# A four-layer graph network: layer 3's join in split halves, head by head, with banks and buffers re-shared

## What was changed

The join is split. W_out is held as w5_h and w5_l in fp32r. As each head's ELU ends, ScalarE copies it to c_hT_h in fp32r, GpSimd subtracts to c_hT_l, and PE adds the head's part of the product, 24 fp32r matmuls into two banks of the join's own (bk_h2). The 16 fp32 matmuls of the join at once go. To free the banks, stream a's mix and output move from bk_ao to bk_at, its keys' product from bk_at to bk_as, and stream c's scores from bk_cs to bk_ct, with new waits on what held each bank. In stream c the probabilities now overwrite the scores, the ELU has one buffer for each of its two steps, and a_res takes the place of a_x. The raw weights land in other buffers at the start, and the load of layer 3's weights waits for three more signals. Every row of TABLE has new places; of those the mixes and the join are shown.

```diff
     "c": [
...
-        ("mix", 0, 451, 432, 448, None, None),
-        ("mix", 1, 502, 439, 502, None, None),
-        ("mix", 2, 507, 444, 507, None, None),
-        ("mix", 3, 512, 450, 512, None, None),
-        ("join", 0, 518, 458, 519, 500, None),
+        ("mix", 0, 432, 428, 452, None, None),
+        ("mix", 1, 439, 435, 501, None, None),
+        ("mix", 2, 445, 439, 507, None, None),
+        ("mix", 3, 448, 444, 510, None, None),
+        ("el", 0, None, None, 455, 416, None),
+        ("el", 1, None, None, 506, 420, None),
+        ("el", 2, None, None, 509, 423, None),
+        ("el", 3, None, None, 513, 426, None),
+        ("join", 0, 442, None, None, None, None),
+        ("join", 1, 450, None, None, None, None),
+        ("join", 2, 453, None, None, None, None),
+        ("join", 3, 457, None, None, None, None),
+        ("h2", 0, None, 452, 519, 501, None),
...
-        bk_at, bk_as, bk_ao = bank("bk_at"), bank("bk_as"), bank("bk_ao")
+        bk_at, bk_as = bank("bk_at"), bank("bk_as")
         bk_b = bank("bk_b")
-        bk_cs, bk_ct, bk_cm = bank("bk_cs"), bank("bk_ct"), bank("bk_cm")
+        bk_ct, bk_cm = bank("bk_ct"), bank("bk_cm")
+        bk_h2 = [bank("bk_h2_0"), bank("bk_h2_1")]
         bk_d = bank("bk_d")
...
-        w5 = sb("w5", [P, HC, D + 2])
+        w5_h, w5_l = sb("w5_h", [P, HC, D + 2], F32R), sb("w5_l", [P, HC, D + 2], F32R)
+        u5 = sb("u5", [P, HC, 2])
...
-        c_s, c_p, c_e = (sb(n, [P, 2, 2, 256]) for n in ("c_s", "c_p", "c_e"))
+        c_s = sb("c_s", [P, 2, 2, 256])
+        c_p = c_s
+        c_e, c_el = sb("c_e", [P, 2, 256]), sb("c_el", [P, 2, 256])
...
-        c_hT = sb("c_hT", [P, HC, 256])
+        c_hT_h, c_hT_l = (sb(n, [P, 2, DC, 256], F32R) for n in ("c_hT_h", "c_hT_l"))
...
-        w_raw = (c_e[:, 0], c_e[:, 1], c_nf[:, 0])
-        w3_raw = (c_s[:, 0], c_s[:, 1], c_p[:, 0], c_p[:, 1])
+        scratch, bor, b1r = c_pT5[:, 0, :], c_pT5[:, 1, :], c_e5[:, 0, :]
+        bv_wide = b_nf[:, :, 0:P]
+        u2_diag = [b_nf[:, :, t * P:(t + 1) * P] for t in range(2)]
+        w_raw = (a_s[:, 0], a_s[:, 1], a_p[:, 0])
         w1_raw = (c_out[:], x3[:])
-        u3_raw = c_h2[:, :, 0:P]
+        w3_raw = (c_s[:, 0], c_s[:, 1], c_e[:], c_el[:])
...
                         sp.wait_ge(k_stacked.sem, k_stacked.at(0))
+                        sp.wait_ge(u2_set.sem, 1)
+                        sp.wait_ge(w1_low_set.sem, 1)
+                        sp.wait_ge(adjT_set.sem, 1)
...
             def ak(g, _):
-                pe.wait_ge(xT_low_set.sem, xT_low_set.at(g))
-                pe.wait_ge(pT_set.sem, pT_set.at(g, -1))
-                split_product(bk_at, (wk_h, wk_l), (a_xT_h, a_xT_l)).then_inc(k_in.sem, 1)
+                pe.wait_ge(ql_set.sem, ql_set.at(g))
+                split_product(bk_as, (wk_h, wk_l), (a_xT_h, a_xT_l)).then_inc(k_in.sem, 1)
 
             def av(g, _):
-                pe.wait_ge(ql_set.sem, ql_set.at(g))
+                pe.wait_ge(kl_set.sem, kl_set.at(g))
                 split_product(bk_as, (a_xT_h, a_xT_l), (wv_h, wv_l)).then_inc(v_in.sem, 1)
 
...
             def a_turn(g, h):
-                if h > 0:
+                if h == 0:
+                    pe.wait_ge(n0.in_ready.sem, n0.in_ready.at(g, -1))
+                elif h % HG == 0:
+                    pe.wait_ge(oT_set.sem, oT_set.at(g, h // HG - 1))
+                else:
                     pe.wait_ge(pT_set.sem, pT_set.at(g, h - 1))
                 pe.wait_ge(pn_set.sem, pn_set.at(g, h))
...
-                        last = pe.matmul(bk_ao[j * DH:(j + 1) * DH, c, :], a_v[:, k, h * DH:(h + 1) * DH],
+                        last = pe.matmul(bk_at[j * DH:(j + 1) * DH, c, :], a_v[:, k, h * DH:(h + 1) * DH],
...
             def cx(g, _):
                 pe.wait_ge(n2.done.sem, n2.done.at(g))
-                pe.wait_ge(cs_set.sem, cs_set.at(g, -1))
-                turn(bk_cs, x3).then_inc(cxT_in.sem, 1)
+                pe.wait_ge(cpT_set.sem, cpT_set.at(g, -1))
+                turn(bk_ct, x3).then_inc(cxT_in.sem, 1)
...
 
             def c_scores(g, h):
                 if h == 0:
-                    pe.wait_ge(rows_set.sem, rows_set.at(g))
-                pe.wait_ge(cs_set.sem, cs_set.at(g, h - 1))
-                pe.matmul(bk_cs[:, 0, :], row_of[:, h, :], c_rows[:], start=True, stop=True).then_inc(cs_in.sem, 1)
+                    pe.wait_ge(cf_set.sem, cf_set.at(g))
+                elif h == 1:
+                    pe.wait_ge(cs_set.sem, cs_set.at(g, 0))
+                else:
+                    pe.wait_ge(cpT_set.sem, cpT_set.at(g, h - 2))
+                pe.matmul(bk_ct[:, 0, :], row_of[:, h, :], c_rows[:], start=True, stop=True).then_inc(cs_in.sem, 1)
 
             def c_turn(g, h):
-                if h > 0:
+                if h < H3 - 1:
+                    pe.wait_ge(cs_set.sem, cs_set.at(g, h + 1))
+                else:
                     pe.wait_ge(cpT_set.sem, cpT_set.at(g, h - 1))
                 pe.wait_ge(cpn_set.sem, cpn_set.at(g, h))
                 turn(bk_ct, c_p[:, h % 2]).then_inc(cpT_in.sem, 1)
...
-            def c_join(g, _):
-                pe.wait_ge(ch_set.sem, ch_set.at(g))
-                pe.wait_ge(n3.in_ready.sem, n3.in_ready.at(g, -1))
-                for m, dst in enumerate((bk_d, bk_cm)):
+            def c_join(g, h):
+
+                if h == 0:
+                    pe.wait_ge(h2a_set.sem, h2a_set.at(g, -1))
+                    pe.wait_ge(h2b_set.sem, h2b_set.at(g, -1))
+                pe.wait_ge(hT_set.sem, hT_set.at(g, h))
+                parts = [(k, a, b) for k in range(DC) for a, b in ((c_hT_h, w5_h), (c_hT_h, w5_l), (c_hT_l, w5_h))]
+                for m, dst in enumerate(bk_h2):
                     flat = dst[:, :, :].rearrange("p a b -> p (a b)")[:, 0:D + 2]
-                    for k in range(HC):
-                        last = pe.matmul(flat, c_hT[:, k, m * P:(m + 1) * P], w5[:, k, :],
-                                         start=(k == 0), stop=(k == HC - 1))
+                    for n, (k, a, b) in enumerate(parts):
+                        last = pe.matmul(flat, a[:, h % 2, k, m * P:(m + 1) * P], b[:, h * DC + k, :],
+                                         start=(h == 0 and n == 0), stop=(h == H3 - 1 and n == len(parts) - 1))
                 last.then_inc(h2_in.sem, 1)
 
             def d_scores(g, _):
                 pe.wait_ge(d5_set.sem, d5_set.at(g))
+                pe.wait_ge(n3.in_ready.sem, n3.in_ready.at(g, -1))
                 spread(bk_d[:, 0, :], c_diag5).then_inc(s5_in.sem, 1)
...
-            def a_out(g, _):
-                copy(a_oT[:], bk_ao[:], o_in, o_in.at(g), oT_set)
+            def a_mix(g, c):
+                act.wait_ge(ao_in.sem, ao_in.at(g, -1))
+                copy(a_oT[:, c, :], bk_at[:, c, :], o_in, o_in.at(g, c), oT_set)
...
                 act.wait_ge(cm_in.sem, cm_in.at(g, h))
-                act.activation(c_e[:, 0], bk_cm[:], ACT.Relu, scale=-1.0).then_inc(cr_set.sem, 1)
+                act.wait_ge(ch_set.sem, ch_set.at(g, h - 1))
+                act.activation(c_e[:], bk_cm[:], ACT.Relu, scale=-1.0).then_inc(cr_set.sem, 1)
                 act.wait_ge(cr_set.sem, cr_set.at(g, h))
-                act.activation(c_e[:, 1], c_e[:, 0], ACT.Exp, scale=-1.0).then_inc(ce_set.sem, 1)
+                act.activation(c_e[:], c_e[:], ACT.Exp, scale=-1.0).then_inc(ce_set.sem, 1)
+
+            def c_el_(g, h):
+
+                act.wait_ge(h2_in.sem, h2_in.at(g, h - 2))
+                copy(c_hT_h[:, h % 2], c_el[:], ch_set, ch_set.at(g, h), hT_high_set)
 
             def w3_high():
                 act.wait_ge(c_loaded.sem, LOADED["c"])
                 for h in range(H3):
                     last = act.activation(w3_h[:, :, h, :], w3_raw[h], ACT.Copy)
                 last.then_inc(w3_high_set.sem, 1)
-
-            def c_join(g, _):
+                for h in range(H3):
+                    last = act.activation(w5_h[:, h * DC:(h + 1) * DC, 0:D], w5_raw[h], ACT.Copy)
+                last.then_inc(w3_high_set.sem, 1)
+
+            def c_h2_(g, _):
                 act.wait_ge(h2_in.sem, h2_in.at(g))
-                act.activation(c_h2[:, 1, :], bk_cm[:, :, :].rearrange("p a b -> p (a b)")[:, 0:D + 2],
...
                 i = h % 2
-                gat_scores((cs_in, cs_in.at(g, h)), (cnf_set, cnf_set.at(g, h)), bk_cs[:, 0, :], c_nf[:, i], c_s[:, i],
+                dve.wait_ge(cpT_in.sem, cpT_in.at(g, h - 2))
+                gat_scores((cs_in, cs_in.at(g, h)), (cnf_set, cnf_set.at(g, h)), bk_ct[:, 0, :], c_nf[:, i], c_s[:, i],
                            c_min[:, i], c_nm[:, i], SLOPE3, cs_set, cs_set.at(g, h), cnm_set)
...
             def c_mix_(g, h):
                 dve.wait_ge(ce_set.sem, ce_set.at(g, h))
-                dve.scalar_tensor_tensor(c_hT[:, h * DC:(h + 1) * DC, :], c_e[:, 1], -1.0, bk_cm[:], ALU.add, ALU.max)\
+                dve.wait_ge(hT_set.sem, hT_set.at(g, h - 1))
```

(177 more changed lines are left out.)

62 lines of the change are left out of this document (27 added, 35 removed).

## The computation

```python
x = layernorm(x + L0(x, adj))   # stream a: masked attention, 8 heads of 32
x = layernorm(x + L1(x, adj))   # stream b: deg * (x Wi + b) + adj (x Wj)
x = layernorm(x + L2(x, adj))   # stream b: one-head graph attention
x = layernorm(x + L3(x, adj))   # streams c and d

def gat_heads(x, adj, W, a):    # x [B,N,F], W [H,F,O], a [H,2O]
    Wh = einsum('bnf,hfo->bhno', x, W)
    e = leaky(f1[:, :, :, None] + f2[:, :, None, :])    # f = Wh . a
    attn = softmax(where(adj > 0, e, -1e9))
    return einsum('bhnm,bhmo->bhno', attn, Wh)

def L3(x, adj):
    h = elu(gat_heads(x, adj, W_heads, a_heads))        # 4 heads, stream c
    h = transpose(h, (0, 2, 1, 3)).reshape(B, N, 1024)
    out = elu(gat_heads(h, adj, W_out[None], a_out[None])[:, 0])   # stream d
    y = relu(out @ w1 + b1) @ w2 + b2 + out
    return layernorm(y) * gamma + beta
```

## Baseline

| | |
|---|---|
| median of 3 runs | 1812.53 us (1810.91 to 1814.99) |
| profiled execution, its own time | 1813.79 us |
| span of its profile | 1812.0 us |
| mean granted TensorE clock | 0.964 of full |
| PE busy | 1694.4 us (94%) |
| DVE busy | 1464.8 us (81%) |
| ACT busy | 1210.1 us (67%) |
| POOL busy | 976.8 us (54%) |
| PE's share of the chain that ended last | 88% |

### One profiled run, no edit

One profiled execution on the slowest core, in us unless ns is written; L12 is line 12 of the kernel. 1 busy time (PEld: TensorE's weight loads), 2 busy tenths in 40 slices (PEclk: granted clock), 3 DMA queues, 4 the chain that ended last, 5 costly groups with the idle time before them and its releaser, 6 DMA issues.

```text
span 1812.0 us, 39168 instructions
## 1 busy us (share of the span) xinstructions
PE 1694.4 (94%) x11024; PEld 1481.9 (82%) x11024; DVE 1464.8 (81%) x5056; ACT 1210.1 (67%) x3372; POOL 976.8 (54%) x1647
## 2 busy tenths in 40 slices
PE   5567999999999999999999999999999999999875
PEld 4445889888888889888888888888888888887763
DVE  4455788888888888888888888888888888888753
ACT  4434678777777778767777778777777778765541
POOL 2243466556655566556655566566655566554331
PEclk7678999999999999999999999999999999999987
DMA  6211111222111111222111112222111112100000
GB/s 212 53 47 45 39 47 46 52 52 52 44 39 39 44 48 47 52 52 52 43 39 39 41 48 50 52 52 52 42 39 41 41 46 52 47 13 7 7 7 12
DMA packets 69736, 82.97 MB, mean 46 GB/s; under 512 B 14784, under 2 KB 44864, under 8 KB 69568
## 3 DMA queue, kind: packets, MB, share of 16 engines
q1 hardware_dynamic: 69120, 81.72, 17.5%
q10 hardware_dynamic: 576, 0.79, 0.2%
HBM read 23.73 MB, written 8.39 MB: 18 GB/s over the span
## 4 chain that ended last, share of the span: by engine, by line
PE 88%; DVE 6%; ACT 2%; issue 2%; SPq 1%; POOL 1%; DMA 1%; DVEq 0%; POOLq 0%; ACTq 0%
PE bk_cm L468 10%; PE bk_cm L546 9%; PE bk_d L459 9%; PE bk_b L459 6%; PE bk_at L452 6%; PE bk_d L647 6%; PE bk_cm L647 6%; PE bk_as L468 5%; PE bk_b L546 5%; PE bk_as L509 4%; PE bk_ct L452 3%; PE bk_ao L527 3%; PE bk_ao L459 3%; PE bk_at L468 3%; PE bk_d L452 2%
## 5 line engine op out<-in xcount | busy, mean ns | idle before, releaser
L1276 POOL TENSOR_SCALAR a_p<-a_p,a_inv 128x256 f32<-128x256 f32 x512 | 283.8, 566 | 177.8 <-DVE a_inv L1038 177.7
L1024 DVE CUSTOM_DVE_ANT_0 a_s<-bk_as,neg 128x256 f32<-128x256 f32 x512 | 196.2, 420 | 135.1 <-PE bk_as L509 105.7
L762 ACT ACTIVATE a_p<-a_s,a_max 128x256 f32<-128x256 f32 x512 | 255.6, 503 | 31.9 <-DVE a_max L1024 23.5
L1276 POOL TENSOR_SCALAR c_p<-c_p,c_inv 128x256 f32<-128x256 f32 x256 | 132.1, 527 | 247.1 <-DVE c_inv L1144 247.1
L452 PE MATMUL bk_at<-ident,a_p 128*128 128x128 f32 x1024 | 159.5, 279 | 14.8 <-ACT a_pT L734 9.6
L734 ACT ACTIVATE a_pT<-bk_at 128x512 f32<-128x512 f32 x256 | 151.8, 593 | 30.6 <-PE bk_at L452 28.4
L1286 POOL TENSOR_SCALAR c_nf<-neg,c_f 128x256 f32<-128x256 f32 x256 | 137.6, 551 | 58.3 <-DVE c_f L1129 58.3
L734 ACT ACTIVATE x3T_h<-bk_cs 128x512 fp32r<-128x512 f32 x32 | 19.2, 599 | 222.7 <-PE bk_cs L452 222.7
L776 ACT ACTIVATE c_p<-c_s,c_nm 128x256 f32<-128x256 f32 x320 | 159.8, 506 | 4.1 <-DVE c_s L1092 4.1
L468 PE MATMUL bk_cm<-c_pT_h,wh_h 128*128 128x256 f32 x512 | 152.5, 298 | 7.2 <-DVE c_hT L1153 7.2
L509 PE MATMUL bk_as<-a_ks,a_qs 96*128 96x256 f32 x512 | 124.8, 327 | 35.9 <-DMA a_ks<-a_kl 13.5
(11 more groups left out here) (205 smaller groups left out, 5564.5 us busy)
## 6 DMA issues: line engine op xcount, KB each, us to landing
a_qs<-a_qh SPq DMA_DIRECT2D x256, 64.0 KB, 2.0
a_ks<-a_kh SPq DMA_DIRECT2D x248, 64.0 KB, 2.0
a_xT<-in_xT_dram SPq DMA_DIRECT2D x32, 256.0 KB, 2.7
a_x<-in_x_dram SPq DMA_DIRECT2D x32, 256.0 KB, 2.9
a_qs<-a_ql SPq DMA_DIRECT2D x128, 64.0 KB, 2.0
out_dram<-c_out SPq DMA_DIRECT2D x32, 256.0 KB, 2.2
a_ks<-a_kl SPq DMA_DIRECT2D x124, 64.0 KB, 2.0
c_hT<-in_a_dram SPq DMA_DIRECT2D x1, 1024.0 KB, 8.2
```

Source lines behind the costliest of these rows:

```text
L762: last = act.activation(a_p[:, h % 2, m, :], a_s[:, h % 2, m, :], ACT.Exp, bias=a_max[:, h % 2, m:m + 1], scale=-1.0, accum_out=a_sum[:, h ...
L1024: last = dve.tensor_tensor_reduce(a_s[:, h % 2, m, :], bk_as[:, m, :], neg[:, m, :], -SCALE, HUGE, ALU.add, ALU.min, a_max[:, h % 2, m:m + 1])
L1276: last = pool.tensor_scalar(p[:, m, :], p[:, m, :], inv[:, m:m + 1], 1.0, ALU.mult, ALU.mult)
```

## A guess before measuring

The prediction took PE (TensorE) to bound the kernel. A shorter join saves 0.9 us an iteration over 32 graphs, 29 us, with nothing for start or drain: 1812.5 - 29 = 1783 us, range 1768 to 1800.

## Measured

Change in run time: +2.4%.

The changed kernel takes 1856.8 us (median, 1855.77 to 1859.44), where the kernel before took 1813.01 us (one run more than in the median above): a ratio of 1.0239, with a 95% interval of 1.0225 to 1.0252. It is 44 us slower. The forecast was 1783 us.

The account below looks back on a forecast made before the run.

Parts of the forecast that it names:

- What bounds the kernel: Full iteration: PE is busy 50.99 of 51.0 us, so shortening its list shortens the iteration if other engines keep up.
- The price of the join: PE's join: 6.79 us of fp32 matmuls become 48 fp32r matmuls, about 5.75 us; 0.9 us less per iteration after 0.1 off.
- None of this is on the path while PE is full: Full iteration: added ACT copies and POOL subtractions bring them to about 40 and 36 us of 50.1, below PE, costing nothing.
- DVE's work stays at 44.7 us: VectorE in a full iteration: its work was to stay unchanged by the change, at 44.7 us.
- Start and drain: Program's ends: drain a few us shorter without the join's wait, start may lose the same by later weight loads; counted nothing.
- The way to the other side: Shared banks make PE, VectorE and GpSimd wait in static order: 1.5 us new PE idle per iteration, about 1831 us; slower 0.08.

## Afterwards

### Why the prediction was wrong

The main cause of the 44 us: GpSimd's long two-input instructions, the new subtraction for the low half of the ELU and the b_res addition that the new order put right behind it, run at the moment when VectorE writes the normalised x3, and VectorE's two instructions are held until they have ended. They take 2.52 us in place of 0.72, and start 0.55 us late because they wait for c_res, a third GpSimd instruction just ahead. TensorE, which has no slack, then waits 1.9 us in each iteration. With the subtraction cut to 2 columns (its result is then left out) and c_res and b_res moved in GpSimd's order the pair takes 0.73 us, and the kernel 1772.3 us in place of 1856.8.

- **What bounds the kernel (right).** The forecast said that TensorE's list sets the iteration. It was busy 50.99 of 51.0 us before, and with the holds gone it was busy 49.94 of 50.3 us.
- **The price of the join (right in direction, the term a little too large).** 6.79 us was to become 5.75 us, plus 0.1. A head's part holds TensorE for 1.52 us, so four take 6.1 us: 0.7 us less, not 1.0, because the first matmul of each group is followed 0.20 us later and not 0.12. TensorE's list as a whole got 0.83 us shorter (50.99 to 50.16 us busy), close to the 0.9 us in the sum; where the rest comes from in the new order was not isolated.
- **"None of this is on the path while PE is full" (the step that failed).** The forecast charged ScalarE and GpSimd with 2.4 and 5.2 us more per iteration, saw them below TensorE's total, and took that as free. The totals were no limit: they rose by 3.2 and 3.5 us, and GpSimd was busy for 33.9 of 52.4 us. What cost was the moment. GpSimd's instructions hold VectorE's, and VectorE stands directly ahead of TensorE at the turn of x3. Adding two such subtractions per graph to the kernel before, right behind c_res and with no other step changed, made it 2.7% slower (1865.0 us), although GpSimd had been idle there.
- **"DVE's work stays at 44.7 us" (wrong).** Its instructions are the same in number, 156 per iteration, but they were busy 47.6 us of 52.4. Held time counts as busy time, and 1.8 of the 2.9 us more are the pair that writes x3. With the pair free it was 45.9 us. About 1 us of what was left is another hold, an instruction on layer 3's scores that took 1.85 us beside a GpSimd addition, where the longest in the kernel before took 0.89; TensorE's remaining wait, 0.37 us, is for the instruction behind it.
- **The clock (left out).** The forecast had no term for it. TensorE was idle for 0.35 us of an iteration up to the turn of x3; after the wait of 1.9 us there the granted clock fell to the 1.2 GHz level in 17 of 27 iterations, and each of these took 53.9 us in place of 52.4: 17 x 1.5 = 26 us of the 63 us lost in the full loop. With waits of 0.9 and 0.7 us (the subtraction cut, or c_res and b_res moved) it never fell there, nor with one of 1.2 us (two subtractions added to the kernel before). Yet the falls are a consequence: with the turn of x3 moved behind the last head's join in TensorE's order they were all gone, and the time was still 1859.6 us, because VectorE's lateness reached TensorE through the scores instead.
- **Start and drain (mis-sized).** They were counted as nothing beyond the 0.9 us of each of the 32 graphs, though only 27 iterations are full. They gave back 17 us (434.7 to 417.3 us outside the 27 full iterations), 6 ahead of them and 11 behind. Which part of the new order did that was not isolated. It is also why 1772.3 us, with the holds gone, is lower than the forecast 1783, though the iteration is 50.28 us and not 50.1: there the 27 iterations take 20 us less than before, and all the rest another 20 us less (434.7 to 415.1).
- **The way to the other side (right in its effect, wrong in its cause).** The forecast's strongest case for a slower kernel was 1.5 us of new idle time per iteration from shared banks and a static order, and 1831 us. The idle time was 2.2 us, and with all banks shared as in the change and the holds removed it was 0.4 us.

The Trainium skill, page "SBUF — State Buffer", section "SBUF: two separate sides", states that VectorE and GpSimd share one pair of SBUF ports as an exclusive lock held for the whole instruction, for VectorE's instructions in a 2-port mode or, against a GpSimd instruction that reads SBUF, with two SBUF inputs, and that whichever starts first gets it and "the other fully blocks". The trace agrees: the two VectorE instructions, each about 0.4 us alone, took 1.25 and 1.35 us and ended within 0.2 us after the end of a GpSimd instruction that had started first (904.78 us against 904.95, 906.02 against 906.13). Who starts first is not clear in every record: with the subtraction cut, VectorE's first instruction started 0.03 us ahead of b_res (880.48 and 880.51 us) and still took 1.46 us. In which mode VectorE's instructions ran, no trace shows. In the timeline of the change VectorE instructions that read a PSUM bank beside one SBUF operand were not held: the masked scores a_s took 0.42 us while c_res ran on GpSimd.

### What to carry to other kernels

An engine with free time is not free to use: before work goes to GpSimd, look at which VectorE instructions will run beside it, and whether a full engine waits for one of them. The signs here were a rise of VectorE's busy time with the same number of instructions (44.7 to 47.6 us), and the same instruction at three times its usual length; both count as busy time, and no wait of VectorE is listed for them. Whether a hold costs anything is read from what the full engine waits for. It then paid to move GpSimd's instructions in their own order (56 us for two steps moved, with all work kept, 1856.8 to 1800.7 us, part of it the wait for c_res), while moving the waiting engine's step brought nothing. So with all its work kept the change is 0.8% faster than the kernel before; no run here kept all the work and freed the pair altogether.

### What was not expected of the hardware

Two GpSimd instructions back to back held two VectorE instructions one after the other: VectorE's first ended only after the first GpSimd instruction (906.05 us) and its second only after the second (907.32 us), so a pair of 0.72 us took 2.52 us. Shorter GpSimd instructions with one tensor input hold too, for less: beside them the pair that writes another layer's normalised x took 1.11 us.

```profile
875.41 1.11 DVE L1051 TENSOR_SCALAR x<-b_t,norm_mv,norm_rstd 128x256 f32<-128x256 f32 x2
...
875.86 1.00 POOL L1327 TENSOR_SCALAR c_s<-c_s,c_inv 128x256 f32<-128x256 f32 x2
```

And a wait of TensorE of 1.9 us, in a loop that otherwise left it idle for 0.35 us an iteration, was at times enough for the granted clock to fall to the 1.2 GHz level, where waits of 1.2 us, in the full loop of the kernel before with two subtractions added, never were.
